# A vision tower with a Mamba block: the scan's last unit in two pieces, and one barrier behind Mamba

## The chip, the cores and the metric

The kernel runs on one Trainium2 chip, on 8 cores. The batch of 64 images is split, 8 images to each core; every core runs the same program on its own images, with no exchange between cores. A core has TensorE (PE in the profile, with its weight loads as PEld), VectorE (DVE), ScalarE (ACT), GpSimd (POOL) and SyncE (SP, which issues the DMAs here). They run side by side and wait for each other through semaphores. The metric is the time of the slowest core in microseconds (us), as the median over runs.

## The reference, cut to what matters

A tower of blocks on [64, 36, 192] tokens: a tokenizer of convolutions, a Mamba block in both directions, a routed attention with an MLP, rotary attention, and a mixture of experts. The change lies in Mamba and at its end. Cut to that:

```python
def _mamba(h, in_w, conv_w, conv_b, xproj_w, dt_w, dt_b, A_log, Dp, out_w):
    u, z = jnp.split(h @ in_w.T, 2, axis=-1)          # 384 channels each
    ...
    u = jax.nn.silu(uc)                               # after a causal convolution
    ...                                               # delta, Bm, Cm from u
    def step(hst, ins):
        d_t, B_t, C_t, u_t = ins
        dA = jnp.exp(d_t[..., None] * A)
        hst = dA * hst + (d_t * u_t)[..., None] * B_t[:, None, :]
        y = jnp.einsum('bds,bs->bd', hst, C_t)        # sum over 16 states
        return (hst, y)
    ...
    y = ys.transpose(1, 0, 2) + u * Dp
    y = y * jax.nn.silu(z)                            # the gate
    return y @ out_w.T
fwd = _mamba(h, *params)
bwd = jnp.flip(_mamba(jnp.flip(h, 1), *params), 1)
return x + 0.5 * (fwd + bwd)
```

## The kernel before

A core holds its 8 images of 36 positions as 288 tokens (TOK) in the free dimension. The 384 channels of Mamba are three groups (DT) of 128 partitions, so a tile of one state is 128 x 864 (YCOLS = 3 x 288). There are 2 directions x 16 states = 32 units, numbered 0 to 31. For each unit:

- ACT writes the decays (exp) into `hs` in PSUM or into a tile of its own (`decays`).
- POOL multiplies du by the row of B (`bu`), or PE turns such a product back from another layout (units in TURNED_UNITS).
- DVE runs the recurrence as one TENSOR_TENSOR_SCAN over all 864 columns (`scan`, line 1351). The columns of an image's first position have a decay of zero, so images and channel groups don't mix.
- DVE multiplies the states by the row of C (`times_c`, line 1359), or POOL does it for the units in POOLED_UNITS.
- PE adds the product to `ps_y` with a matmul by the identity (`add`, line 1072). A bank of PSUM has 512 fp32 columns, so each sum is a matmul of 512 and one of 352 columns. In the trace an fp32 matmul is two passes, each with a weight load.

Units 30 and 31 are neither turned nor pooled. Behind unit 31 DVE multiplies each channel group of `ps_y` by the gate (`mb_y`, line 1415, three products of 288 columns): group 0 waits for `half_summed`, which the 512-column matmul of unit 31 raises, groups 1 and 2 for `sum_done`, the end of the whole sum. PE projects each group as it comes (line 1131), nine matmuls in three token tiles, and DVE adds the result into the residual R (line 1419).

Each engine's program is written out by hand in the order of its queue. At the end of the tokenizer and of Mamba stands `give_back`: a barrier of all engines (line 168), the clearing of that part's semaphores on POOL (line 169), and a second barrier (line 170). The next part then takes the same semaphores again. Behind Mamba comes the layer normalization `fln`: its statistics, three TENSOR_SCALARs and others on DVE (lines 769 to 785), a square root on ACT behind a table load (line 799), a warm-up of PE with 12 matmuls that nobody reads (line 147), then transposes (line 832). Beside it POOL fills some tiles of the next part (`fat_vb`, `fat_ctxT`, lines 1446 and 1448, and rows of ones in `ffn_norm` and `ffn_mix`, line 1728).

Of the kernel before, what the change touches and what calls it, by code (L numbers as in the profile page):

```python
# [23 lines left out]
ALU = mybir.AluOpType  # L24
# [16 lines left out]
TOK = IMGS * POS  # L41
P = 128
BANK = 512
# [31 lines left out]
DT = D_INNER // P  # L75
# [4 lines left out]
RING = 4  # L80
HS_RING = 2
ROW_RING = 8
C_LAG = 3
LATE_FROM = 6


POOL_LAG = 3
# [62 lines left out]
class Mem:  # L150


    def __init__(self, nc, ctx, tag, taken=None):
        self.nc, self.ctx, self.tag, self.taken = nc, ctx, tag, [] if taken is None else taken

# [4 lines left out]
        return self.ctx.enter_context(self.nc.psum_tensor(f"{self.tag}_{name}", shape, F32))  # L160

    def sem(self, name):
        self.taken.append(self.nc.alloc_semaphore(name=f"{self.tag}_{name}"))
        return self.taken[-1]

    def give_back(self):

        self.nc.all_engine_barrier()
        self.nc.clear_and_free_semaphores(self.taken)
        self.nc.all_engine_barrier()  # L170

    def sems(self, names):
        return [self.sem(n) for n in names.split()]
# [682 lines left out]
def mamba(nc, weights, R, ident, bcD, later_weights, diags):  # L856
# [7 lines left out]
    with ExitStack() as ctx:  # L864
        m = Mem(nc, ctx, "mb")
# [18 lines left out]
        bu = [m.sb(f"bu{v}", [P, DT, TOK]) for v in range(RING)]  # L884
        prod = [m.sb(f"prod{v}", [P, DT, TOK]) for v in range(2)]
        kept, prod_p = ([m.sb(f"{n}{v}", [P, DT, TOK]) for v in range(KEPT_RING)] for n in ("kept", "prod_p"))
        b_row, c_row = ([m.sb(f"{n}{v}", [P, TOK]) for v in range(ROW_RING)] for n in ("b_row", "c_row"))
# [27 lines left out]
        def flat(t):  # L915
            return t[:].rearrange("p d t -> p (d t)")
# [13 lines left out]
        def pieces(k):  # L930
# [2 lines left out]
            edge = min(b, (a // BANK + 1) * BANK)  # L933
            return [(x, z) for x, z in ((a, edge), (edge, b)) if x < z]

        def slot(n):

            at = BANK % TP if n in turned else 0
            return hs[n % HS_RING][:, at:at + YCOLS]
# [41 lines left out]
        def _(pe):  # L981
# [87 lines left out]
            def add(x, n):  # L1069
                for at in range(0, YCOLS, BANK):  # L1070
                    at_cols = slice(at, min(at + BANK, YCOLS))
                    last = pe.matmul(ps_y[:, at_cols], ident[:], flat(x)[:, at_cols], start=n == 0, stop=n == UNITS - 1)  # L1072
                    if n == UNITS - 1 and at == 0:
                        last.then_inc(half_summed, 1)
                return last

            def total(n):
                i = own.index(n)
                pe.wait_ge(c_done, i + 1)
                add(prod[i % 2], n).then_inc(sum_done, 1)  # L1080

            def total_pooled(n):
                i = pooled.index(n)
# [20 lines left out]
            for n in range(UNITS):  # L1104
                for d in range(2):
                    for t in range(TILES):
                        if n == TURN_AT[d][t]:
                            turn_du(d, t)
                if n == 3:
                    xproj(1)  # L1110
                if n == 6:
                    dt_(1)
                if n == 8:
                    skips(1)
                if n - POOL_LAG in pooled:
                    total_pooled(n - POOL_LAG)
                if n + HS_RING in turned:
                    turn_back(n + HS_RING)
                if n == UNITS - 1:
                    for late in range(UNITS - POOL_LAG, UNITS - 1):  # L1120
                        if late in pooled:
                            total_pooled(late)
                if n in own:
                    total(n)
                if n == 0:
                    skips(0)
# [180 lines left out]
        def _(dve):  # L1307
# [45 lines left out]
            def times_c(n):  # L1353
# [3 lines left out]
                if i >= 2:  # L1357
                    dve.wait_ge(sum_done, i - 1)
                dve.tensor_tensor(prod[i % 2][:], slot(n).rearrange("p (k t) -> p k t", t=TOK),  # L1359
                                  c_row[n % ROW_RING][:].unsqueeze(1).to_broadcast([P, DT, TOK]), ALU.mult).then_inc(c_done, 1)  # L1360

            def own_conv(k):

                o, x = by_image(u[0][:, k, :]), by_image(u_pre[:, k, :])
                dve.wait_ge(u_copied[k], 1)
                for j in range(KS):
                    to, of, tap = o[:, :, j:POS], x[:, :, 0:POS - j], W["taps"][:, k, KS - 1 - j:KS - j]
                    if j == 0:
                        dve.tensor_scalar(to, of, tap, None, ALU.mult).then_inc(tap_done, 1)
                    else:  # L1370
                        dve.wait_ge(tap_done, j)
                        dve.scalar_tensor_tensor(out=to, in0=of, scalar=tap, in1=to, op0=ALU.mult, op1=ALU.add
                                                 ).then_inc(tap_done, 1)
# [24 lines left out]
                    dve.wait_ge(bu_done, 1)  # L1398
                last = dve.tensor_tensor_scan(hs[0][:, k * TOK:(k + 1) * TOK], kept[1][:, k, :], bu[0][:, k, :], 0.0, ALU.mult, ALU.add)
            last.then_inc(scan_done, 1)  # L1400
            for n in range(UNITS):
                if n > 0:
                    scan(n)
                if n in own:
                    times_c(n)
                if n == 10:
                    other_steps()
            dve.wait_ge(sum_p_done, len(pooled))
            dve.wait_ge(z_done, 1)
            for k in range(DT):  # L1410
# [6 lines left out]
            for t in range(TILES):  # L1417
                dve.wait_ge(out_mm, t + 1)
                dve.scalar_tensor_tensor(out=R[:, t, :], in0=out_banks[t][0:TP, 0:D], scalar=0.5, in1=R[:, t, :],
                                         op0=ALU.mult, op1=ALU.add).then_inc(out_added, 1)  # L1420
        m.give_back()


class Operands:
# [936 lines left out]


def tower(nc, A, tokens):
    offD = nc.dram_tensor("offset_scratch", [IMGS, OFF_CH, POS], F32).ap()
    bcD = nc.dram_tensor("bc_scratch", [2, 2 * N_STATE, TOK], F32).ap()
    scD = nc.dram_tensor("score_scratch", [1, TOK], F32).ap()
# [158 lines left out]
```

## Time and profile before

| | |
|---|---|
| median of 3 runs | 320.94 us (320.36 to 321.6) |
| profiled execution, its own time | 318.57 us |
| its span on the slowest core (core 7) | 317.2 us (312.7 to 317.2 over the cores) |
| PE busy | 285.9 us, 90% of the span |
| DVE busy | 229.1 us, 72% |
| ACT busy | 183.9 us, 58% |
| POOL busy | 131.7 us, 42% |

A busy engine is not a bounding one by itself: matmuls are pipelined and shares are means over stages. What bounds a stage is read from the chain of work that ended last and from what ends the idle time there. Times in the rows are microseconds from the start of the span unless marked ns.

### The profile page before, as it was taken

Reading aid. Unit: us, or ns where it says so; the run is one execution under the profiler, and the core shown is the slowest. Engines: PE = TensorE matmul, PEld = TensorE weight load, DVE = VectorE, ACT = ScalarE, POOL = GpSimd, SP = SyncE. Lnnn points to the kernel's source line nnn. Section 1 sums busy time; section 2 is a strip of 40 time slices with the busy share of each in tenths; the row PEclk is TensorE's granted clock in tenths of the full one; section 3 lists DMA queues with packets and bytes.
Section 4 is the critical chain, followed back from the end, with each engine's and each line's share of the span. In section 5 each row is a group of like instructions: output and inputs, shape, how many; then the busy total and the mean of one; then the engine's idle time right before and its main releaser. Section 6 shows DMA issues by size and latency. Waiting matters only on the chain. (4 is left out here: it accounts for less than half of the span.)

```text
span 317.2 us, 4645 instructions; the slowest of 8 cores (312.7 to 317.2 us)
## 1 busy us (share of the span) xinstructions
PE 285.9 (90%) x1641; PEld 207.0 (65%) x1641; DVE 229.1 (72%) x371; ACT 183.9 (58%) x380; POOL 131.7 (42%) x90
## 2 busy tenths in 40 slices
PE   8998899999689899896988798799989899999897
PEld 7455568677676675453544444677879677898576
DVE  0869899993142588999999996678730578538873
ACT  2868996720026659896899852395343276344330
POOL 0000389650010399969999990271140071002100
PEclk9979999999979579998899999999999999979999
DMA  6945891000000779949668900000000000000000
GB/s 131 209 96 144 196 227 37 26 26 22 0 0 7 73 201 227 259 86 168 155 83 225 250 7 0 1 2 2 1 2 0 0 2 0 2 2 1 1 2 28
DMA packets 18001, 23.01 MB, mean 73 GB/s; under 512 B 4452, under 2 KB 15953, under 8 KB 17882
## 3 DMA queue, kind: packets, MB, share of 16 engines
q1 hardware_dynamic: 17978, 22.72, 32.3%
q8 instruction: 13, 0.21, 0.3%
q14 instruction: 10, 0.08, 0.1%
HBM read 22.37 MB, written 0.33 MB: 72 GB/s over the span
## 5 line engine op out<-in xcount | busy, mean ns | idle before, releaser
L1301 POOL TENSOR_TENSOR mb_bu<-mb_du,mb_b_row 128x864 f32<-128x864 f32 x23 | 47.0, 2062 | 0.8 <-DMA mb_b_row<-bc_scratch 0.8
L438 PE MATMUL tok_ring<-tok_wts,tok_stem_pt 120*96 120x288 f32 (+1 forms) x160 | 42.3, 415 | 3.3 <-DVE tok_wts L702 1.8
L618 POOL TENSOR_TENSOR tok_wts<-tok_wts,tok_coords_b 96x576 f32<-96x576 f32 x7 | 20.9, 2994 | 41.7 <-DVE tok_wts L696 41.7
L438 PEld LDWEIGHTS tok_ring<-tok_wts,tok_stem_pt 120*96 120x96 f32 (+1 forms) x160 | 25.6, 165 | 17.1 <-issue 2.5
L1205 ACT ACTIVATE mb_hs<-mb_delta,mb_a_neg 128x288 f32<-128x288 f32 x69 | 30.9, 491 | 9.5 <-DVE mb_prod L1359 6.3
L1283 POOL TENSOR_TENSOR mb_prod_p<-mb_kept,mb_c_row 128x864 f32<-128x864 f32 x15 | 30.3, 2025 | 3.3 <-DVE mb_kept L1351 3.1
L1072 PE MATMUL mb_ps_y<-mb_prod,ident 128*128 128x512 f32 (+1 forms) x68 | 28.4, 540 | 1.8 <-DVE mb_prod L1359 1.7
L1072 PE MATMUL mb_ps_y<-mb_prod_p,ident 128*128 128x512 f32 (+1 forms) x60 | 25.7, 559 | 0.0
L555 ACT ACTIVATE tok_wts<-tok_coords_b,tok_pix_xy 120x576 f32<-120x576 f32 x35 | 24.9, 780 | 0.0
L1351 DVE TENSOR_TENSOR_SCAN mb_hs<-mb_hs,mb_bu 128x864 f32<-128x864 f32 x12 | 23.4, 1948 | 1.2 <-ACT mb_hs L1205 1.2
L702 DVE TENSOR_TENSOR tok_wts<-tok_wts,tok_coords_b 120x1152 f32<-120x1152 f32 (+2 forms) x12 | 23.1, 1921 | 0.4
L1351 DVE TENSOR_TENSOR_SCAN mb_kept<-mb_hs,mb_bu 128x864 f32<-128x864 f32 x11 | 21.4, 1943 | 0.7 <-ACT mb_hs L1205 0.7
L1072 PEld LDWEIGHTS mb_ps_y<-mb_prod,ident 128*128 128x128 f32 x68 | 12.1, 193 | 13.6 <-issue 9.5
L2151 PE MATMUL exp_ps<-exp_feat,w_exp_w 64*128 64x288 f32 x144 | 18.8, 409 | 1.1 <-DVE exp_hh L2319 1.1
L1359 DVE TENSOR_TENSOR mb_prod<-mb_hs,mb_c_row 128x864 f32<-128x864 f32 x17 | 18.0, 1057 | 0.6
L1072 PEld LDWEIGHTS mb_ps_y<-mb_prod_p,ident 128*128 128x128 f32 x60 | 11.6, 199 | 10.2 <-issue 7.7
L696 DVE TENSOR_SCALAR tok_wts<-tok_wts 120x1152 f32<-120x1152 f32 (+2 forms) x14 | 16.2, 1155 | 2.4 <-ACT tok_wts L555 2.4
L2151 PEld LDWEIGHTS exp_ps<-exp_feat,w_exp_w 64*128 64x128 f32 x144 | 14.5, 187 | 5.0 <-DVE exp_hh L2319 2.0
L2210 POOL TENSOR_TENSOR exp_gated<-exp_hh,exp_sg 128x288 f32<-128x288 f32 (+1 forms) x4 | 3.2, 792 | 33.5 <-ACT exp_sg L2223 29.8
L562 ACT ACTIVATE tok_sampled<-tok_ring 96x288 f32<-96x288 f32 x16 | 6.5, 408 | 17.9 <-PE tok_ring L438 17.9
L478 PE MATMUL tok_ps_dcn<-tok_w_dcn,tok_sampled 96*96 96x192 f32 x96 | 16.1, 326 | 0.6 <-ACT tok_sampled L562 0.6
L478 PEld LDWEIGHTS tok_ps_dcn<-tok_w_dcn,tok_sampled 96*96 96x96 f32 x96 | 15.4, 163 | 1.2 <-issue 1.0
(362 smaller groups left out, 611.6 us busy)
## 6 DMA issues: line engine op xcount, KB each, us to landing
mb_c_row<-bc_scratch SPq DMA_DIRECT2D x32, 144.0 KB, 7.0
tok_coords_b<-offset_scratch SPq DMA_DIRECT2D x7, 540.0 KB, 11.1
mb_b_row<-bc_scratch SPq DMA_DIRECT2D x24, 144.0 KB, 7.2
w_exp_w<-in_e_w SPq DMA_DIRECT2D x6, 384.0 KB
tok_w_dcn<-in_dcn_w SPq DMA_DIRECT2D x1, 1152.0 KB, 8.9
w_mlp_w<-in_ffn_w SPq DMA_DIRECT2D x2, 576.0 KB
tok_patches<-in_patches SPq DMA_DIRECT2D x6, 168.0 KB, 4.3
w_inp_w<-in_in_w SPq DMA_DIRECT2D x1, 576.0 KB
```

The source lines that it names most:

```text
L438: return pe.matmul(ps_smp[n % 2][h][:, 0:HALF_SMP], stem_pt[0:rows, n, k, :], wts[n % HAT_RING][0:rows, k, h * HALF_SMP:(h + 1) * HALF_SMP ...
L478: last = pe.matmul(ps_dcn[:, 0:D], sampled[:, k, t * TP:(t + 1) * TP], w_dcn[:, k, :], start=k == 0, stop=k == TAPS - 1)
L555: last = act.activation(y.rearrange("p (h s) -> p h s", h=2) if n == 0 else y, src, ACT.Abs, bias=pix_xy[:, 1 + k:2 + k])
L618: pool.tensor_tensor(w, w, coords_b[0:PT_LAST, n, 1, :], ALU.mult).then_inc(wts_last, 1)
L702: dve.tensor_tensor(w, w, coords_b[:, n, 1, :].unsqueeze(1).to_broadcast([PT, b - a, SMP]), ALU.mult).then_inc(wts_done, 1)
L1072: last = pe.matmul(ps_y[:, at_cols], ident[:], flat(x)[:, at_cols], start=n == 0, stop=n == UNITS - 1)
L1205: last = act.activation(out, (delta, delta1)[d][:, k, :], ACT.Exp, scale=a_neg[:, k, s:s + 1])
L1283: pool.tensor_tensor(prod_p[i % KEPT_RING][:], kept[i % KEPT_RING][:], c_row[n % ROW_RING][:].unsqueeze(1).to_broadcast([P, DT, TOK]), ALU ...
L1301: pool.tensor_tensor(bu[i % RING][:], du[d][:], b_row[i % ROW_RING][:].unsqueeze(1).to_broadcast([P, DT, TOK]), ALU.mult).then_inc(bu_done, 1)
L1351: dve.tensor_tensor_scan(o, a, x, 0.0, ALU.mult, ALU.add).then_inc(scan_done, 1)
L1359: dve.tensor_tensor(prod[i % 2][:], slot(n).rearrange("p (k t) -> p k t", t=TOK), c_row[n % ROW_RING][:].unsqueeze(1).to_broadcast([P, DT, ...
L2151: last = pe.matmul(bank[g][0:rows(q), 0:TOK], lhs, featT[half, c, :], start=c == 0, stop=c == THIRDS - 1)
```

## The change

1. Unit 31 is taken in two pieces of columns, 0 to 576 (channel groups 0 and 1) and 576 to 864 (group 2). DVE scans and multiplies the first piece, then scans and multiplies the second (`last_part`). PE sums the first piece as 512 and 64 columns and raises `half_summed` after the 512, then sums the 288 columns of the second (`total_last`). The gate products stand behind both pieces on DVE and wait for the same semaphores as before.
2. Behind Mamba `give_back_later` takes the place of `give_back`: 80 unused semaphores are set aside, then come one barrier and the clear on POOL. The parts behind it take their semaphores from those 80 first, so they don't wait for the clear. The tokenizer keeps its two barriers.

```diff
+SPARE = 80
...
     def sem(self, name):
-        self.taken.append(self.nc.alloc_semaphore(name=f"{self.tag}_{name}"))
+        self.taken.append(Mem.unused.pop() if Mem.unused else self.nc.alloc_semaphore(name=f"{self.tag}_{name}"))
         return self.taken[-1]
...
+    def give_back_later(self, count):
+
+        Mem.unused.extend([self.nc.alloc_semaphore(name=f"spare_{i}") for i in range(count)])
+        self.nc.all_engine_barrier()
+        self.nc.clear_and_free_semaphores(self.taken)
...
+        def last_parts():
+
+            return [slice(0, (DT - 1) * TOK), slice((DT - 1) * TOK, YCOLS)]
...
+            def total_last():
+
+                i = own.index(UNITS - 1)
+                for h, cols_ in enumerate(last_parts()):
+                    pe.wait_ge(c_done, i + 1 + h)
+                    for at in range(0, YCOLS, BANK):
+                        a, b = max(at, cols_.start), min(at + BANK, cols_.stop)
+                        if a < b:
+                            last = pe.matmul(ps_y[:, a:b], ident[:], flat(prod[i % 2])[:, a:b], start=False, stop=b in (BANK, YCOLS))
+                            if h == 0 and at == 0:
+                                last.then_inc(half_summed, 1)
+                last.then_inc(sum_done, 1)
...
-                if n in own:
+                if n == UNITS - 1:
+                    total_last()
+                elif n in own:
                     total(n)
...
+            def last_part(h):
+
+                n = UNITS - 1
+                i, v, at = own.index(n), plain.index(n) % RING, last_parts()[h]
+                if h == 0:
+                    dve.wait_ge(decay_done, UNITS)
+                    dve.wait_ge(bu_done, plain.index(n) + 1)
+                    dve.wait_ge(c_in[n % ROW_RING], 16 * (n // ROW_RING + 1))
+                    dve.wait_ge(sum_done, i - 1)
+                o = slot(n)[:, at]
+                dve.tensor_tensor_scan(o[:, ::-1], o[:, ::-1], flat(bu[v])[:, at][:, ::-1], 0.0, ALU.mult, ALU.add
+                                       ).then_inc(scan_done, 1)
+                dve.wait_ge(scan_done, n + 1 + h)
+                k = slice(at.start // TOK, at.stop // TOK)
+                dve.tensor_tensor(prod[i % 2][:, k, :], o.rearrange("p (k t) -> p k t", t=TOK),
+                                  c_row[n % ROW_RING][:].unsqueeze(1).to_broadcast([P, k.stop - k.start, TOK]), ALU.mult
+                                  ).then_inc(c_done, 1)
...
-            for n in range(UNITS):
+            for n in range(UNITS - 1):
                 if n > 0:
                     scan(n)
                 if n in own:
                     times_c(n)
                 if n == 10:
                     other_steps()
+            for h in range(2):
+                last_part(h)
...
-        m.give_back()
+        m.give_back_later(SPARE)
```

DVE's queue at the end of Mamba, from unit 30's scan on, before (the scan stands as SCALAR_TENSOR_TENSOR with `mb_hs<-mb_hs,mb_bu`):

```order
L1351 SCALAR_TENSOR_TENSOR mb_hs<-mb_hs,mb_bu 128x864
L1359 TENSOR_TENSOR mb_prod<-mb_hs,mb_c_row 128x864
L1351 SCALAR_TENSOR_TENSOR mb_hs<-mb_hs,mb_bu 128x864
L1359 TENSOR_TENSOR mb_prod<-mb_hs,mb_c_row 128x864
L1415 TENSOR_TENSOR mb_y<-mb_ps_y,mb_z_gate 128x288 x3
L1419 SCALAR_TENSOR_TENSOR R<-mb_free,R 96x192 x2
L1419 SCALAR_TENSOR_TENSOR R<-mb_hs,R 96x192
```

The same place on DVE after the change:

```order
L1377 SCALAR_TENSOR_TENSOR mb_hs<-mb_hs,mb_bu 128x864
L1385 TENSOR_TENSOR mb_prod<-mb_hs,mb_c_row 128x864
L1398 SCALAR_TENSOR_TENSOR mb_hs<-mb_hs,mb_bu 128x576
L1402 TENSOR_TENSOR mb_prod<-mb_hs,mb_c_row 128x576
L1398 SCALAR_TENSOR_TENSOR mb_hs<-mb_hs,mb_bu 128x288
L1402 TENSOR_TENSOR mb_prod<-mb_hs,mb_c_row 128x288
L1461 TENSOR_TENSOR mb_y<-mb_ps_y,mb_z_gate 128x288 x3
L1465 SCALAR_TENSOR_TENSOR R<-mb_free,R 96x192 x2
L1465 SCALAR_TENSOR_TENSOR R<-mb_hs,R 96x192
```

Unit 31 is four instructions where it was two; nothing else in the row has moved.

PE's queue at the same place, from unit 30's sum on, before (`mb_ps_y` is the sum, `mb_y` feeds the output projection):

```order
L1072 MATMUL mb_ps_y<-mb_prod,ident 128x512
L1072 MATMUL mb_ps_y<-mb_prod,ident 128x352
L1072 MATMUL mb_ps_y<-mb_prod,ident 128x512
L1072 MATMUL mb_ps_y<-mb_prod,ident 128x352
L1131 MATMUL mb_free<-w_outp_w,mb_y 96x192 x2
L1131 MATMUL mb_hs<-w_outp_w,mb_y 96x192
```

And after:

```order
L1085 MATMUL mb_ps_y<-mb_prod,ident 128x512
L1085 MATMUL mb_ps_y<-mb_prod,ident 128x352
L1101 MATMUL mb_ps_y<-mb_prod,ident 128x512
L1101 MATMUL mb_ps_y<-mb_prod,ident 128x64
L1101 MATMUL mb_ps_y<-mb_prod,ident 128x288
L1157 MATMUL mb_free<-w_outp_w,mb_y 96x192 x2
L1157 MATMUL mb_hs<-w_outp_w,mb_y 96x192
```

The 352 columns of unit 31's second matmul are now 64 and 288, with a wait for the second product between them. The barrier that goes is no row of these lists; POOL, ACT and SP issue the same instructions in the same order as before.

## Rows read from the trace of the kernel before

**Rows 1.** The page: the span, and the chain's shares by engine.

```profile
span 317.2 us, 4645 instructions; the slowest of 8 cores (312.7 to 317.2 us)
...
PE 30%; DVE 3%; ACT 2%; issue 1%; DVEq 0%
```

**Rows 2.** The chain that ended last, its beginning: start, duration, what.

```profile
201.17 2.83 PE fln_ps_t L147 x24
204.00 0.61 PE fln_ps_t L832 x6
```

**Rows 3.** Timeline of DVE, units 30, 31 and after: start, duration, what [idle before].

```profile
190.51 1.06 DVE L1359 TENSOR_TENSOR mb_prod<-mb_hs,mb_c_row 128x864 f32<-128x864 f32 x1
191.49 1.95 DVE L1351 TENSOR_TENSOR_SCAN mb_hs<-mb_hs,mb_bu 128x864 f32<-128x864 f32 x1
193.47 1.06 DVE L1359 TENSOR_TENSOR mb_prod<-mb_hs,mb_c_row 128x864 f32<-128x864 f32 x1
195.85 1.31 DVE L1415 TENSOR_TENSOR mb_y<-mb_ps_y,mb_z_gate 128x288 f32<-128x288 f32 x3 [1.32 <-PE mb_ps_y L1072]
...
199.63 0.35 DVE L1419 SCALAR_TENSOR_TENSOR R<-mb_hs,R 96x192 f32<-96x192 f32 x1
201.17 0.88 DVE L769 BATCH_NORM_STATS2 fln_stats<-R 96x6 f32<-96x192 f32 x3 [1.19 <-PEq L170]
```

**Rows 4.** Timeline of PE, unit 31's sum and the output projection.

```profile
194.59 1.72 PE L1072 MATMUL mb_ps_y<-mb_prod,ident 128*128 128x512 f32 x4 [1.24 <-DVE mb_prod L1359]
196.45 0.86 PE L1131 MATMUL mb_free<-w_outp_w,mb_y 128*96 128x192 f32 x4
...
199.10 0.49 PE L1131 MATMUL mb_hs<-w_outp_w,mb_y 128*96 128x192 f32 x2
```

**Rows 5.** Two lines of DVE: count, ns least/median/most, first and last start.

```profile
L1399 DVE TENSOR_TENSOR_SCAN mb_hs<-mb_kept,mb_bu x3: 742/767/2514, 110.1 to 111.4; 128x288 f32<-128x288 f32 x3
```
```profile
L1415 DVE TENSOR_TENSOR mb_y<-mb_ps_y,mb_z_gate x3: 446/457/458, 195.8 to 196.7; 128x288 f32<-128x288 f32 x3
```

**Rows 6.** The barriers' lines 168 to 170, after the tokenizer and after Mamba.

```profile
L168 DVEq EVENT_SEMAPHORE  x2: 21/21/21, 86.7 to 200.2; - x2
L169 POOLq EVENT_SEMAPHORE_RANGE_CLEAR  x2: 312/362/413, 86.9 to 200.4; - x2
L170 DVEq EVENT_SEMAPHORE  x2: 21/21/21, 87.4 to 201.1; - x2
```

**Rows 7.** SP's own waits from 186 to 206: total, times, longest.

```profile
SPq L170 <- PEq L170: 0.8, 1, 0.8
```

**Rows 8.** Timeline of all engines behind the barriers.

```profile
201.13 0.47 POOL L1446 MEMSET fat_vb<- 108x128 f32 x2 [10.85 <-POOLq L170]
...
201.66 0.57 POOL L1448 MEMSET fat_ctxT<- 32x576 f32 x1
...
202.29 0.33 POOL L1728 MEMSET ffn_norm<- 1x288 f32 x1
202.30 0.35 DVE L776 TENSOR_SCALAR fln_var<-fln_mv 96x3 f32<-96x3 f32 x1
...
203.23 0.95 DVE L785 TENSOR_SCALAR fln_x<-R,fln_mv,fln_r 96x192 f32<-96x192 f32 x3
```

**Rows 9.** Line 776 in the normalization before Mamba.

```profile
L776 DVE TENSOR_SCALAR mln_var<-mln_mv x1: 167/167/167, 88.7 to 88.7; 96x3 f32<-96x3 f32 x1
```

**Rows 10.** Timeline of POOL from 107 to 115.

```profile
110.80 4.93 POOL L1301 TENSOR_TENSOR mb_bu<-mb_du,mb_b_row 128x864 f32<-128x864 f32 x2 [0.75 <-DMA mb_b_row<-bc_scratch]
```

**Rows 11.** Windows, core 7 (last: core 1): stretch, length, PE PEld DVE ACT POOL busy, clock, DMA.

```profile
104.60:114.90 10.30, 9.32 (x24) 6.75 (x23) 8.06 (x13) 5.41 (x13) 6.41 (x5) 0.50 0.73 114
...
278.00:282.10 4.10, 3.51 (x39) 3.35 (x39) 0.91 (x5) 2.59 (x6) 0.00 (x0) 1.00 0.00 0
282.10:285.60 3.50, 3.50 (x18) 3.46 (x16) 1.79 (x10) 0.89 (x2) 0.00 (x0) 0.51 0.02 5
```
```profile
202.60:317.10 114.50, 106.07 (x837) 87.50 (x837) 74.05 (x199) 53.92 (x121) 23.94 (x30) 1.00 0.01 3
```

More of the change, by code:

```diff
@@ L150 @@
 class Mem:
+    unused = []
     def __init__(self, nc, ctx, tag, taken=None):
@@ L1071, in add @@
                     at_cols = slice(at, min(at + BANK, YCOLS))
-                    last = pe.matmul(ps_y[:, at_cols], ident[:], flat(x)[:, at_cols], start=n == 0, stop=n == UNITS - 1)
-                    if n == UNITS - 1 and at == 0:
-                        last.then_inc(half_summed, 1)
+                    last = pe.matmul(ps_y[:, at_cols], ident[:], flat(x)[:, at_cols], start=n == 0, stop=False)
                 return last
@@ L2363, in tower @@
 def tower(nc, A, tokens):
+    Mem.unused.clear()
     offD = nc.dram_tensor("offset_scratch", [IMGS, OFF_CH, POS], F32).ap()
```

## The prediction

> **What bounds the kernel now.** I began with the page: the span is 317.2 us, and the chain of work that ended last is TensorE (PE) for 30% of the span, VectorE (DVE) for 3% and ScalarE (ACT) for 2%, with no DMA in it [rows 1]. Each core runs the same program by itself, so a microsecond taken off the path of every core is one off the metric. In order of time the chain begins with PE's warm-up at 201.17 us, right behind the barriers after Mamba [rows 2]. So whatever starts it earlier moves all of it, and the question is only what sets 201.17.
>
> For that I read the timeline of DVE and of PE over the last units of Mamba. DVE runs scan and product in turn without a gap until unit 31: scan at 191.49 for 1.95, product at 193.47 for 1.06, ending 194.53. Then it stands still for 1.32 until the sum of the first 512 columns is there; three gate products follow from 195.85, and the last add into R ends at 199.63 + 0.35 = 199.98 [rows 3]. PE waits 1.24 for that product, starts unit 31's sum at 194.59, and after the first gate product it runs the output projection back to back, 18 passes from 196.45 to 199.59 [rows 4]. These 3.14 us are more than the two gate products still to come, so the end of Mamba hangs on when gate product 0 starts. Last come the barriers: DVE is idle for 1.19 from 199.98 to 201.17 [rows 3].
>
> **The change, part one: unit 31 in two pieces.** One scan and one product over 864 columns become a scan and a product over 576 and then over 288. Prices of DVE instructions: a scan takes 1.95 over 864 columns [rows 3] and 0.742 to 0.767 over 288 where nothing disturbs it [rows 5], so 1.35 over 576 (midway, as 576 is). A product takes 1.06 over 864 [rows 3]; a 288-column one with one operand in PSUM and one in SBUF takes 0.46 [rows 5]; so 0.76 over 576. From a scan to the product that waits for it 0.03 pass (191.49 + 1.95 to 193.47); a scan that waits for nothing starts 0.08 before the product ahead of it ends (190.51 + 1.06 against 191.49) [rows 3].
>
> - First piece: 191.49 + 1.35 + 0.03 + 0.76 = 193.63.
> - Second piece: scan from 193.55 to 194.30, product from 194.33 to 194.79. The four instructions cost DVE 0.26 more than the two.
> - PE starts a sum 0.06 after the product ends (194.53 to 194.59) and gate product 0 starts 1.26 after that (195.85) [rows 3, 4]. From 193.63 this gives 193.69 and 194.95. DVE is done with its second piece at 194.79, so the wait moved under that piece and 0.16 of it is left.
>
> Gate product 0 thus starts at 194.95 instead of 195.85: **0.90 earlier**. What could be late next? PE's sum of the last 288 columns: it can start at 194.85, has one third of the 864 columns that now take 1.72 [rows 4], and even with the tail of a pass it is over by 195.6. Gate product 1 then starts at 195.6 and ends at about 196.05, product 2 at 196.5 (three take 1.31 [rows 3]). PE begins the projection at 195.55, needs 1.05 for each third, and so asks for gate product 1 at 196.6. It is there. The one added matmul of 64 columns (two passes) falls into the time in which PE waits for the second piece. The wait for an old sum, which now stands ahead of the first scan and could hold all of DVE's queue, asks for unit 29's; the product of unit 31 waits for the same one today without idle time ahead of it [rows 3], and PE has only unit 30's left by then. Bounds of this part: DVE's own chain allows gate product 0 at 194.8 at best (1.05 gained); with 0.1 more for each of the two scans 0.75 is left.
>
> **Part two: one barrier.** The first barrier lets DVE go at 200.2, the second at 201.1; between them GpSimd (POOL) clears the semaphores, which takes 413 ns alone [rows 6], and SP shows a wait of 0.8 for the second [rows 7]. DVE's first instruction comes about 0.1 behind the second release (201.17 [rows 3] behind 201.1). With one barrier it would come 0.1 behind 200.2, at 200.30: **0.87 earlier**, between SP's 0.8 and the 0.9 of the two releases as they are rounded. PE's warm-up and ACT's table load stand behind the same release and move as much. The clear itself stays, but only POOL stands behind it.
>
> **The price of that: POOL against DVE.** POOL's five memsets no longer start with the rest. Its clear ends at 200.4 + 0.41 = 200.8 [rows 6], so its first memset comes near 200.9, 0.2 earlier than now, while DVE's normalization moves by 0.87. Do they touch? They do today: the first small TENSOR_SCALAR of this normalization, at 202.30, takes 0.35, while POOL runs a memset from 202.29 [rows 8]; in the normalization before Mamba, with POOL idle, the same instruction takes 0.167 [rows 9]. This costs up to 0.18 now, and I reckon 0.12 on the path, as the next small one overlaps it. After the change (times with part two alone) it would stand at 201.43, and the memset that takes 0.57 at 201.46: a tie, closer than these rows resolve. If DVE is first, the 0.12 is won back, of which I count half, since the warm-up then holds PE until its end at 204.00 [rows 2]. If the memset is first, DVE waits for up to 0.57 and ends about 0.25 later than in step. Further on, the three instructions that write x (203.23 now [rows 8], then from 202.24) meet the memset of 202.29, which then runs from 202.09 for 0.33, and the one behind it, for up to 0.19 each. So this term lies between a gain of 0.06 and a loss of 0.5. I take a **loss of 0.10**: DVE comes first in the tie by a hair, and one of the later meetings costs about what today's does.
>
> The Trainium skill ("SBUF — State Buffer", section on who interferes with whom) says that a VectorE instruction in a two-port mode, as tensor_scalar can be, and a GpSimd instruction exclude each other for the whole instruction, by issue order. By that rule the worse branch would hold in full wherever a memset is issued first, and the sum would be 1.3 rather than 1.7. The trace agrees as far as today's 0.35 against 0.17 goes.
>
> **Sum.** 0.90 + 0.87 - 0.10 = 1.67 us. Against the profiled execution that is 318.57 to 316.9 (its span 317.2 to 315.5). Its time is 2.4 below the median of the runs, 320.94; the stretch that changes is the same in all of them, so I take the same 1.67 off: 319.27, or 0.52% less. A measurement of this kernel can tell about 0.5% from no change, 1.6 us: the forecast sits on that edge.
>
> **The rivals.**
> - *The memsets cost 0.3 to 0.5.* For it: 0.35 against 0.17 [rows 8, 9]. Against it: the tie leans to DVE. With 0.45 lost the gain is 0.90 + 0.87 - 0.45 = 1.3: 319.6. Chance 17%.
> - *The second barrier's time turns into another wait*, such as engines held while the clear runs. For it: the clear is 0.41 of the 0.87 [rows 6]. Against it: it stands on POOL alone. Gain 1.67 - 0.5 = 1.2 or less: 319.8. Chance 6%.
> - *The small scan is slow.* One of the three 288-column scans took 2.51 us [rows 5]. It ran from 111.4 on, beside two POOL products that fill 110.80 to 115.73 [rows 10]; in unit 31 POOL has been idle since 190.3 (10.85 before its memset at 201.13 [rows 8]). If it held here, the second piece would end 1.75 later, gate product 0 would start at 196.55, and 0.70 would be lost where 0.90 was to be won: 320.94 + 0.70 - 0.87 + 0.10 = 320.9. Chance 3%.
> - *The clock takes it back.* On core 7 the granted clock falls to 0.51, the lower of its two levels (1.2 GHz, not 2.4), from 282.1 to 285.6, behind a stretch in which PE was busy for 3.51 of 4.10; core 1 has 1.00 all the way and takes 114.5 from its release to the end [rows 11], where core 7 takes 317.2 - 201.1 = 116.1 [rows 1, 6]. So such a stretch costs 1.6. Where it falls depends on how the program lies in time, and the shift changes that. One more on the slowest core: 320.9, chance 10%. One fewer: 317.7, chance 4%.
> - *Slower.* The clock drops in the chain behind Mamba for longer, as it did from 104.6 to 114.9 at 0.50 [rows 11]. At half clock each microsecond holds back half a microsecond of PE-bound work, so 10.3 cost 5.1, and 320.94 - 1.67 + 5.1 = 324.4. It ends slower by over 0.5% from 6.5 us at half clock on (1.67 + 1.60 over one half). Against it: core 1 stays at 1.00 from its release to its end [rows 11], and the change shortens PE's two idle gaps at the end of Mamba. Chance 4%.
>
> **How the numbers follow.** The forecast case (gain 1.3 to 2.1) has 56%, of which about four fifths lie past 1.6. With the case of one clock stretch fewer and a little of the milder rivals, faster by over 0.5% has 51%. The rest of the forecast case, the memsets, the barrier, the slow scan and the clock stretch give 45% for within 0.5%. Slower has 4%. The range goes down to 318.2 (all bounds on the good side, and a part of the clock case) and up to 321.0, which takes in the slow scan and one clock stretch; it leaves out the long clock drop and a fall below 318.2.
>
> **What the changed profile would show.** Scans of about 1.35 and 0.75 and products of 0.76 and 0.46; DVE idle before gate product 0 for about 0.15 instead of 1.32; gate product 0 about 3.45 after the scan of unit 31 begins, instead of 4.36; 18 projection passes without a gap; one barrier, with DVE idle for about 0.32 instead of 1.19 behind the last add; memsets beginning 0.6 after PE's warm-up. The first TENSOR_SCALAR behind it tells the term I am least sure of: 0.17 if DVE was first, over 0.5 if the memset was. The prediction is wrong if gate product 0 still waits over 0.5 for its sum, if something other than the release starts the warm-up, or if the stretch from the release to the end is longer than now at an equal clock.

## The result, and the profile after

The changed kernel takes 319.29 us (median of 19 runs, 317.93 to 321.6) and the kernel before 320.2 (19 runs). The ratio is 0.9967, 95% interval 0.9951 to 0.9983: 1.06 us less, between 0.54 and 1.57. I had forecast 319.3 and a gain of 0.52%. It is 0.33%: faster, since the interval leaves out 1, but inside the half per cent that I had called no change. In some runs the cores of one die (0 to 3, or 4 to 7) run longer than the others at a lower clock; those runs are in the medians, but in no ratio and no mean here or below.

The page of the changed kernel, with the chain's shares by engine:

```profile
span 317.3 us, 4640 instructions; the slowest of 8 cores (313.9 to 317.3 us)
...
PE 32%; DVE 2%; ACT 2%; issue 1%; DVEq 0%
```

Its profiled execution took 318.61 us, and the one of before 318.57: the two spans show no gain at all (317.3 against 317.2 in [rows 1]). So the place of the change has to be read by itself. The timeline of core 1, all engines, over unit 31 and what follows (start, duration, what, idle before):

```profile
190.26 1.06 DVE L1385 TENSOR_TENSOR mb_prod<-mb_hs,mb_c_row 128x864 f32<-128x864 f32 x1
191.23 1.35 DVE L1398 TENSOR_TENSOR_SCAN mb_hs<-mb_hs,mb_bu 128x576 f32<-128x576 f32 x1
192.62 0.76 DVE L1402 TENSOR_TENSOR mb_prod<-mb_hs,mb_c_row 128x576 f32<-128x576 f32 x1
193.30 0.75 DVE L1398 TENSOR_TENSOR_SCAN mb_hs<-mb_hs,mb_bu 128x288 f32<-128x288 f32 x1
193.43 1.92 PE L1101 MATMUL mb_ps_y<-mb_prod,ident 128*128 128x512 f32 x6
194.08 0.46 DVE L1402 TENSOR_TENSOR mb_prod<-mb_hs,mb_c_row 128x288 f32<-128x288 f32 x1
194.69 0.46 DVE L1461 TENSOR_TENSOR mb_y<-mb_ps_y,mb_z_gate 128x288 f32<-128x288 f32 x1 [0.15 <-PE mb_ps_y L1101]
195.30 0.86 PE L1157 MATMUL mb_free<-w_outp_w,mb_y 128*96 128x192 f32 x4
195.38 0.82 DVE L1461 TENSOR_TENSOR mb_y<-mb_ps_y,mb_z_gate 128x288 f32<-128x288 f32 x2 [0.23 <-PE mb_ps_y L1101]
...
197.95 0.49 PE L1157 MATMUL mb_hs<-w_outp_w,mb_y 128*96 128x192 f32 x2
198.47 0.35 DVE L1465 SCALAR_TENSOR_TENSOR R<-mb_hs,R 96x192 f32<-96x192 f32 x1
199.12 1.28 ACT L808 ACT_TABLE_LOAD   x1 [7.08 <-PEq L178]
199.16 0.88 DVE L778 BATCH_NORM_STATS2 fln_stats<-R 96x6 f32<-96x192 f32 x3 [0.33 <-PEq L178]
...
199.75 0.47 POOL L1492 MEMSET fat_vb<- 108x128 f32 x2 [9.05 <-POOLq L178]
200.27 0.57 POOL L1494 MEMSET fat_ctxT<- 32x576 f32 x1
200.28 0.59 DVE L785 TENSOR_SCALAR fln_var<-fln_mv 96x3 f32<-96x3 f32 x1
...
200.90 0.33 POOL L1774 MEMSET ffn_norm<- 1x288 f32 x1
201.18 0.34 POOL L1774 MEMSET ffn_mix<- 1x288 f32 x1
201.46 0.95 DVE L794 TENSOR_SCALAR fln_x<-R,fln_mv,fln_r 96x192 f32<-96x192 f32 x3
202.84 0.59 ACT L820 ACTIVATE ffn_norm<-fln_ps_t,w_fln_gb 96x288 f32<-96x288 f32 x1 [1.72 <-PE fln_ps_t L841]
```

Read it from the start of unit 31's scan. Gate product 0 comes 194.69 - 191.23 = 3.46 behind it, where it was 195.85 - 191.49 = 4.36 [rows 3]: 0.90 gained. From the last add into R to DVE's next instruction it is 0.33 idle, where it was 1.19 [rows 3]: 0.86, or 0.87 before rounding. The small TENSOR_SCALAR takes 0.59, where it was 0.35 [rows 8], right beside a memset that starts 0.01 ahead of it. On all eight cores these three read alike, within 0.01 us.

The chain that ended last begins at the same place as in [rows 2]:

```profile
199.16 2.83 PE fln_ps_t L148 x24
201.99 0.85 PE fln_ps_t L841 x6
```

The warm-up takes the same 2.83, but the six transposes behind it take 0.85 and not 0.61: they now wait for x. ACT's write of `ffn_norm` follows their end, so it comes 201.99 + 0.85 - 199.16 = 3.68 behind the release, where it was 204.00 + 0.61 - 201.17 = 3.44: 0.24 lost. On the path the change gains 0.90 + 0.87 - 0.24 = **1.53 us**, on every core.

From there to the end nothing was edited, but the clock differs. Windows of core 1 (stretch, length, then PE, PEld, DVE, ACT and POOL busy, granted clock, DMA):

```profile
199.10:280.00 80.90, 76.01 (x621) 63.12 (x623) 50.84 (x131) 43.16 (x97) 20.73 (x26) 1.00 0.01 1
280.00:283.40 3.40, 3.40 (x18) 3.40 (x16) 1.82 (x11) 1.11 (x3) 0.00 (x0) 0.51 0.00 0
283.40:290.10 6.70, 6.70 (x57) 6.09 (x55) 5.16 (x15) 3.84 (x7) 0.79 (x1) 1.00 0.01 4
290.10:305.30 15.20, 14.42 (x93) 9.85 (x92) 10.42 (x28) 4.28 (x11) 2.37 (x3) 0.81 0.00 1
```

There is the half-clock stretch of [rows 11] (1.2 GHz where 2.4 is full), and behind it 15.2 us at 0.81, a level that the trace of before doesn't have. From the start of the experts (the first write of `exp_feat`) to the end, over the traces of both kernels, cores without the half-clock stretch and with at most 3.8 us at 0.81 take 36.7 to 36.9; those with the half-clock stretch 38.4 to 38.5, which is 1.65 more; cores 0, 2 and 3, with 15 us at 0.81 alone, take 38.7 to 38.9, which is 2.0 more; core 1 has both and takes 40.27. Core 1's span is therefore no measure of the change.

### The profile page after: what moved, and what is told of

Its sections match the earlier page's. It is cut to its first block and busy times, and to the rows that moved or that the text cites. A ratio compares the mean times of both kernels' runs of the same rounds, so it can differ in the third digit from the quotient of the medians.

```text
span 317.3 us, 4640 instructions; the slowest of 8 cores (313.9 to 317.3 us)
## 1 busy us (share of the span) xinstructions
PE 289.0 (91%) x1643; PEld 209.2 (66%) x1643; DVE 231.8 (73%) x373; ACT 184.0 (58%) x380; POOL 132.3 (42%) x90
## 5 line engine op out<-in xcount | busy, mean ns | idle before, releaser
L447 PE MATMUL tok_ring<-tok_wts,tok_stem_pt 120*96 120x288 f32 (+1 forms) x160 | 41.3, 409 | 3.5 <-DVE tok_wts L711 1.9
L2197 PE MATMUL exp_ps<-exp_feat,w_exp_w 64*128 64x288 f32 x144 | 20.9, 445 | 0.8 <-DVE exp_hh L2365 0.8
L1377 DVE TENSOR_TENSOR_SCAN mb_hs<-mb_hs,mb_bu 128x864 f32<-128x864 f32 x11 | 21.4, 1945 | 0.0
L2197 PEld LDWEIGHTS exp_ps<-exp_feat,w_exp_w 64*128 64x128 f32 x144 | 15.9, 205 | 5.2 <-DVE exp_hh L2365 1.5
L1385 DVE TENSOR_TENSOR mb_prod<-mb_hs,mb_c_row 128x864 f32<-128x864 f32 x16 | 16.9, 1058 | 0.5
```

Source lines behind the costliest of these rows:

```text
L447: return pe.matmul(ps_smp[n % 2][h][:, 0:HALF_SMP], stem_pt[0:rows, n, k, :], wts[n % HAT_RING][0:rows, k, h * HALF_SMP:(h + 1) * HALF_SMP ...
L1377: dve.tensor_tensor_scan(o, a, x, 0.0, ALU.mult, ALU.add).then_inc(scan_done, 1)
L2197: last = pe.matmul(bank[g][0:rows(q), 0:TOK], lhs, featT[half, c, :], start=c == 0, stop=c == THIRDS - 1)
```

## Experiments

The kernels were run in three groups, each with the kernel before beside it, and ratios are to the kernel before of the same group. The record gives chip 12 for the first and the second group and chip 9 for the third, so whether the first two differ by the chip or by the hour is open. "Mean core" and "slowest core" are spans averaged over the runs; the time is the slowest core's span and 1.3 us around it. A "late" core is one that comes late to gate product 0. Where I say of how many cores something holds, it was read on each of the eight cores of a run's one profiled execution.

### First group: each part alone, and both kernels again

The kernel before took 319.84 here (35 runs; the others had 12 each), mean core 316.64, slowest 318.35. The kernel before again, with no edit, as the scale of what a measurement says:

> The kernel before, unchanged, as a second program beside itself: what a measurement here tells from no change, and a second trace of before. Theory (the change gains 0.90 by the pieces and 0.87 by the barrier and gives 0.24 back to POOL's memsets; the 0.81 stretch of the granted clock seen near 290 to 305 us in the profile of the changed kernel has nothing to do with the change): ratio 1.000 within 0.002, and stretches at 0.81 can show in this trace too. Rival (the change itself brings that stretch): no stretch at 0.81 on any of its cores.

Measured 320.07, ratio 1.0009 (0.9982 to 1.0036). No 0.81 stretch in its trace, a half-clock stretch near 280 on one core of eight. Of its cores those come last that were already late at Mamba's end; core 2 is the slowest, 318.6 us, and keeps the full clock there:

```profile
core 2: 318.6 us, clock 0.963
```

```profile
278.00:282.00 4.00, 3.62 (x33) 3.51 (x33) 2.84 (x14) 1.53 (x5) 0.00 (x0) 1.00 0.00 0
282.00:290.00 8.00, 7.41 (x67) 7.04 (x68) 4.80 (x21) 4.07 (x9) 0.00 (x0) 1.00 0.01 2
```

The pieces alone:

```diff
-        m.give_back_later(SPARE)
+        m.give_back()
```

> Unit 31 in two pieces, but both barriers kept. Theory: gate product 0 starts 3.46 us after unit 31's first scan (4.36 before), the release of the second barrier comes 0.90 earlier, the first small TENSOR_SCALAR of the normalization takes 0.35 as before, and the time falls by 0.9 us, 0.28%. Rival (what the pieces gain is lost later): the release comes 0.9 earlier and the time stays.

Measured 318.97, ratio 0.9983 (0.9959 to 1.0007). Timeline of DVE, core 7:

```profile
193.71 1.35 DVE L1398 TENSOR_TENSOR_SCAN mb_hs<-mb_hs,mb_bu 128x576 f32<-128x576 f32 x1
...
197.18 0.46 DVE L1461 TENSOR_TENSOR mb_y<-mb_ps_y,mb_z_gate 128x288 f32<-128x288 f32 x1 [0.15 <-PE mb_ps_y L1101]
...
202.49 0.88 DVE L778 BATCH_NORM_STATS2 fln_stats<-R 96x6 f32<-96x192 f32 x3 [1.18 <-PEq L173]
...
203.62 0.35 DVE L785 TENSOR_SCALAR fln_var<-fln_mv 96x3 f32<-96x3 f32 x1
```

The 0.90 of the pieces is here whole (197.18 - 193.71 = 3.47), the two barriers keep their 1.18, and the TENSOR_SCALAR stays at 0.35. The mean core comes down by 1.04, the slowest by 0.53. Seven cores of eight have the half-clock stretch near 280.

The barrier alone:

```diff
-        m.give_back()
+        m.give_back_later(SPARE)
```

(In the kernel before, with the new method and the line in `sem` that takes a spare semaphore.)

> One barrier, unit 31 in one piece. Theory: DVE is idle for 0.33 us behind the last add instead of 1.19, the first small TENSOR_SCALAR takes 0.60 instead of 0.35, ACT's write of ffn_norm starts 3.79 after the release instead of 3.56, and the time falls by 0.87 - 0.24 = 0.63 us, 0.20%. Rival (the memsets' place costs more than the barrier gives): no gain, or a loss.

Measured 318.48, ratio 0.9967 (0.9939 to 0.9994). Timeline of DVE and POOL, core 6:

```profile
195.97 1.32 DVE L1424 TENSOR_TENSOR mb_y<-mb_ps_y,mb_z_gate 128x288 f32<-128x288 f32 x3 [1.32 <-PE mb_ps_y L1081]
...
200.42 0.36 DVE L778 BATCH_NORM_STATS2 fln_stats<-R 96x6 f32<-96x192 f32 x1 [0.32 <-PEq L178]
...
201.54 0.57 POOL L1457 MEMSET fat_ctxT<- 32x576 f32 x1
201.55 0.59 DVE L785 TENSOR_SCALAR fln_var<-fln_mv 96x3 f32<-96x3 f32 x1
```

The idle stretches of 1.32 stay, the one of 1.19 is 0.32, and the tie with the memset is lost exactly as in the changed kernel. On all cores gate product 0 to `ffn_norm` takes 8.14 us and not 8.78: 0.64 gained, which is 0.87 less 0.24 to within 0.01. So the memset's price belongs to the barrier alone, and the two parts add up (0.90 + 0.64 = 1.54). The mean core comes down by 0.98 and the slowest by 0.92, so here both fall alike. Four cores of eight have the half-clock stretch near 280, and the two latest, 1 and 3, don't. Windows of core 1:

```profile
279.00:283.00 4.00, 3.41 (x38) 3.25 (x39) 0.90 (x4) 2.43 (x5) 0.00 (x0) 1.00 0.00 0
283.00:287.00 4.00, 4.00 (x37) 3.74 (x35) 3.23 (x15) 1.19 (x3) 0.00 (x0) 1.00 0.01 4
```

PE stands still for 0.59 of 4.00 there, and the clock stays full behind it: that gap alone doesn't bring the stretch.

The changed kernel again, with no edit:

> The changed kernel once more, on the chip of the three others. Theory: the sum of the two halves, 1.53 us or 0.48%, so a ratio of 0.995, and a trace whose granted clock shows a stretch at 0.81 no more often than that of the kernel before. Rival (the change brings the 0.81 stretch): the stretch is here on all cores and not in the trace of before, and the ratio is 0.997 or more.

Measured 319.34, ratio 0.9986 (0.9962 to 1.0009). The ratio that I expected, 0.995, lies outside the interval. There is no 0.81 stretch in this trace, and the gain is no larger than in the first measurement; that speaks against that stretch as what ate it, though only one of the 12 runs has a trace. The spans of its cores:

```profile
core 0: 317.2 us, clock 0.957
core 1: 317.9 us, clock 0.962
...
core 5: 312.7 us, clock 0.973
...
core 7: 318.7 us, clock 0.957
```

Core 5 is the one core without a half-clock stretch near 280. Windows of core 7, the slowest:

```profile
279.60:283.70 4.10, 3.51 (x39) 3.36 (x39) 0.93 (x4) 2.50 (x5) 0.00 (x0) 1.00 0.00 0
283.70:287.10 3.40, 3.40 (x17) 3.40 (x15) 1.69 (x10) 0.89 (x2) 0.00 (x0) 0.50 0.02 5
```

It was late at Mamba's end already (gate product 0 at 197.97) and lost 1.65 more here. Over its runs this kernel's mean core is 1.41 below that of before, its slowest 0.58. This set the question of the rest: does the half-clock stretch meet the late cores more often than it did?

### Second group: the memsets moved, and the stretch near 280 filled

In this group the clock stood at 0.81 for 20 to 33 us at the end of many cores (before: 323.18, 17 runs), and only 6 runs of most kernels were made, 13 of the last. Its times can't tell a fraction of a per cent, and I read no gain from the ratios; its traces tell the steps. First the clear moved behind the five memsets, so that these start with the release:

```diff
-        self.nc.clear_and_free_semaphores(self.taken)
+        Mem.to_clear = self.taken
...
             pool.memset(t[DH:DH + 1, 0, :], 1.0).then_inc(sem, 1)
+    nc.clear_and_free_semaphores(Mem.to_clear)
```

> The changed kernel, with POOL's clear of the semaphores put behind its five memsets instead of ahead of them. Theory (POOL's memsets hold up DVE's TENSOR_SCALARs, and the clear only shifts them): the memsets begin 0.07 us after the release as in the kernel before, the first small TENSOR_SCALAR takes 0.35 again instead of 0.60, ACT writes ffn_norm 3.56 after the release instead of 3.79, so 0.24 us come back. Rival (the clear itself holds up the other engines): ACT's write comes when it did, or the clear's new place shows as a delay of its own.

Measured 320.91, ratio 0.9869 (0.9814 to 0.9925). Timeline behind the release, core 6:

```profile
200.91 0.57 POOL L1494 MEMSET fat_ctxT<- 32x576 f32 x1
...
201.54 0.33 POOL L1774 MEMSET ffn_norm<- 1x288 f32 x1
201.55 0.35 DVE L785 TENSOR_SCALAR fln_var<-fln_mv 96x3 f32<-96x3 f32 x1
```

Then the two memsets of ones behind the normalization as well (POOL: three memsets, the clear, a wait for the third tile of x, the two memsets of ones):

```diff
         ops.prepare(pool)
-        for t, sem in ((normT, ones_set), (mixT, mix_ones)):
-            pool.memset(t[DH:DH + 1, 0, :], 1.0).then_inc(sem, 1)
+    nc.clear_and_free_semaphores(Mem.to_clear)
     norm_done, h_done = layer_norm(...)
+        pool.wait_ge(Mem.normed, TILES)
+        for t, sem in ((normT, ones_set), (mixT, mix_ones)):
+            pool.memset(t[DH:DH + 1, 0, :], 1.0).then_inc(sem, 1)
```

> The changed kernel, with POOL in the order: three memsets of fat_vb and fat_ctxT, clear, wait for the three instructions that write fln_x, the two memsets of ones. Theory: no memset stands beside a TENSOR_SCALAR, the first small one takes 0.17, ACT writes ffn_norm at 3.45 after the release, 0.35 earlier than in the changed kernel, bounded by PE's warm-up by then. Rival (the 0.35 or 0.60 is DVE's own): it takes 0.35 or more here too.

Measured 322.28, ratio 0.9899 (0.9834 to 0.9963). Core 6:

```profile
202.41 0.57 POOL L1495 MEMSET fat_ctxT<- 32x576 f32 x1
202.72 0.29 DVE L782 BATCH_NORM_AGGREGATE fln_mv<-fln_stats 96x2 f32<-96x6 f32 x3
203.04 0.17 DVE L786 TENSOR_SCALAR fln_var<-fln_mv 96x3 f32<-96x3 f32 x1
```

The same instruction on the same operands takes 0.17 with no memset beside it, 0.35 beside one of 0.33, and 0.59 beside one of 0.57. Each time it ends 0.03 behind the memset that started just ahead of it (200.27 + 0.57 = 200.84 and 200.28 + 0.59 = 200.87; 201.54 + 0.33 = 201.87 and 201.90). From the engines' release to `ffn_norm` the path takes 3.46, 3.56 and 3.80 in these three cases, on all eight cores. So the longest costs 0.34 against none, the one of before 0.10. The Trainium skill ("SBUF — State Buffer", section on who interferes with whom) says that of a tensor_scalar in a two-port mode and a GpSimd instruction the second to issue is blocked to the end of the first. The two cases with a memset agree, 0.35 and 0.59 against 0.17; whether this TENSOR_SCALAR is in such a mode, no trace shows. Not every instruction is held: BATCH_NORM_AGGREGATE, which stands beside the 0.57 memset here, takes 0.29 as elsewhere, and the three TENSOR_SCALARs that write x take 0.95 both here, with POOL idle, and in the changed kernel, where the first of them starts at 201.46 and the memset of `ffn_mix` ends at 201.52.

Next a filler: three products of the identity, written nowhere that matters, ahead of the gate in the experts' PE program, where PE stood still for about 0.6 of 4.1 us before the half-clock stretch ([rows 11]: 3.51 busy of 4.10).

```diff
+            warm_up(pe, ps_g, ident, 3)
             gate()
```

In the changed kernel, and then in the kernel before:

> The changed kernel, with three matmuls that nobody reads in PE's wait ahead of the gate of the experts, near 278 us. Theory (the slowest core of the changed kernel is held back because cores that are late by then often meet a half-clock stretch right behind that wait, which costs 1.65 us): no core's granted clock falls to half between 275 and 290, the mean core span falls by about 0.8 us and the slowest core's by 1.2 or more against the changed kernel, and the spread of the core spans, 1.8 us in the changed kernel, falls to about 1.4. Rival (the spread is chance): the time moves by less than the 0.25 that the fillers could cost, either way.

> The kernel before, with the same three matmuls. Theory: its cores lose the half-clock stretch near 280 us too, so the mean core span falls by 0.6 to 0.8 us, but its slowest core gains less, since its late cores rarely had that stretch; the difference of e7 to this run is then the whole 1.53 us of the change in the mean core and in the slowest core alike. Rival (the change itself gains only 1.0 us): e7 and this run differ by 1.0 in both.

Measured 319.39, ratio 0.986 (0.9818 to 0.9903), and 322.34, ratio 0.9954 (0.9926 to 0.9982). In both traces no core has a half-clock stretch between 275 and 290, where cores 0 to 3 of the kernel with the memsets apart, in the same group, have it at 280 to 282. The kernel with the clear last, without a filler, has it on no core either, so in this group alone the absence could be chance. The 0.81 stretch is untouched: in both it stands on cores 4 to 7 for 20 to 33 us. It is another thing than the half-clock stretch, and the filler has no hold on it. Between these two runs the mean core differs by 1.8 ± 0.6, in line with the 1.53 of the path.

### Third group: the filler with and without the change

All four of these ran together (before: 319.35, 35 runs, mean core 316.48, slowest 318.03). First all three edits in one kernel (the change, the memsets and the clear of the second of them, the filler):

> The changed kernel with POOL's fills apart from DVE's TENSOR_SCALARs (as in e6) and with three matmuls in PE's wait ahead of the experts' gate (as in e7): the best version that the runs so far point to. Theory: 1.53 + 0.34 less on every core's own path than before, and no half-clock stretch near 280 us, so the mean core span 2.5 us and the slowest core 2.5 us below before, a ratio of 0.992. Rival (the slowest core is set by chance alone): the ratio is that of the path, 0.994, or above.

Measured 317.48, ratio 0.9934 (0.9906 to 0.9963). The mean core is 2.51 below before, as expected, and the slowest 2.12 ± 0.36 where 2.5 was expected.

> e7 once more, since its chip granted a clock of 0.81 for 30 us near the end on most cores, with or without the change. Theory: as for e7: no half-clock stretch between 275 and 290 on any core; against the changed kernel in the same call the mean core falls by 0.8 us and the slowest core by 1.2 or more. Rival (the spread of the changed kernel's cores is chance): both fall by the same 0.8.

Measured 317.42, ratio 0.9941 (0.9913 to 0.9968).

> e8 once more, for the same reason. Theory: against before, the mean core falls by 0.5 to 0.8 us and the slowest core by less than the mean; e10 is 1.53 us below this run, mean core and slowest core alike. Rival: e10 is only 1.0 below it.

Measured 318.99, ratio 0.9986 (0.9962 to 1.001).

> The changed kernel on the chip of the three others. Theory: the mean core 1.4 to 1.5 us below before, the slowest core only 0.4 to 1.0, and core spans spread wider than in before (1.8 against 1.1 us). Rival (the spread was the chip's): the same spread as before, and both fall by 1.5.

Measured 318.35, ratio 0.9975 (0.9942 to 1.0007). The mean core fell by 2.00 ± 0.19, more than the 1.4 to 1.5 expected and more than the path's 1.53, for which no run gives a reason. The slowest fell by 0.97, and the spread (the standard deviation of a run's eight core spans) is 1.7 against 1.0 in the kernel before, both as expected.

| third group | mean core | slowest core |
|---|---|---|
| before | 316.48 ± 0.07 | 318.03 ± 0.16 |
| changed | 314.48 ± 0.18 | 317.06 ± 0.39 |
| before, filler | 315.87 ± 0.15 | 317.49 ± 0.23 |
| changed, filler | 314.26 ± 0.15 | 316.15 ± 0.25 |
| changed, memsets apart, filler | 313.97 ± 0.12 | 315.91 ± 0.33 |

(± is the standard error over the runs.) With the filler in both, the change takes 1.61 off the mean core and 1.34 ± 0.34 off the slowest: the path's 1.53 arrives within the error. Without it, it takes 2.00 off the mean and 0.97 ± 0.42 off the slowest. Windows of core 2 of the changed kernel with the filler, the slowest of its trace, at the place where the slowest core of the changed kernel's repeat in the first group lost 1.65:

```profile
280.00:284.00 4.00, 4.00 (x44) 3.88 (x44) 1.07 (x4) 2.78 (x6) 0.00 (x0) 1.00 0.00 0
284.00:288.10 4.10, 4.10 (x37) 3.87 (x35) 3.12 (x15) 1.11 (x3) 0.00 (x0) 1.00 0.02 4
```

PE is busy without a break (4.00 of 4.00, where it was 3.51 of 4.10) and the clock stays. Over the traces of the five filled kernels none of 40 cores has a half-clock stretch there. I had expected too much of the filler: it takes 0.22 ± 0.23 off the mean core of the changed kernel (0.8 expected) and 0.91 ± 0.46 off its slowest (1.2 or more). In the kernel before it takes 0.61 off the mean and 0.54 ± 0.28 off the slowest, about the same. The memsets apart bring another 0.29 ± 0.19 and 0.24 ± 0.41 beside the expected 0.34, so the times can't tell the last two rows apart.

## Why the prediction was right or wrong

**The pieces: right.** Scans of 1.35 and 0.75, products of 0.76 and 0.46, 0.15 of idle time ahead of gate product 0, and 3.46 from the scan to it, each as worked out. The wait of gate product 1 for the sum of the last columns came too: it starts 0.69 behind product 0, where 0.65 was worked out (195.6 against 194.95). It costs nothing, since PE starts the projection at 195.30 and asks for product 1 only a third of it later. The projection keeps its 3.14, from 195.30 to 198.44.

**The barrier: right.** 0.87, from the chain's start against the last add; the engines' release no longer contains the clear, and the first memset comes 199.75 - 199.16 = 0.59 behind the warm-up (forecast 0.6). The rival that the time turns into another wait fell: nothing else ends DVE's idle stretch.

**The memsets: mis-sized, and the tie fell the other way.** This is the step "0.10 lost, DVE comes first by a hair". The memset goes first, on every core of every trace with this order (the TENSOR_SCALAR takes 0.58 to 0.60 on each). So the term is 0.24 and not 0.10. It isn't the 0.45 of the rival's sum either: the kernel before already pays for a memset of 0.33 at this place, so only the difference to one of 0.57 is lost, and the later meeting that the prediction priced cost nothing (the writes of x take 0.95 as before). The three traces give the scale: 0, 0.10 and 0.34 of path for a memset of none, 0.33 and 0.57. The rows could not tell this tie: 201.43 against 201.46 came from starts rounded to 0.1. By the letter of the prediction's last sign (a stretch from the release to the end that is longer than now at an equal clock) this term makes it wrong: cores without a clock stretch take about 0.24 longer from the release on.

**From the path to the metric: the step that failed.** I wrote that "a microsecond taken off the path of every core is one off the metric". The path gave 1.53 on every core, and the metric about 1.06 in the first measurement, whose interval just reaches 1.57. The repeats gave less than the path too, 0.58 ± 0.32 in the first group and 0.97 ± 0.42 in the third, each against the kernel before beside it, while the mean core fell by 1.41 ± 0.28 and 2.00 ± 0.19. Weighted by their errors the three gains come to 0.9 ± 0.2. What grew is the distance from a run's mean core to its slowest: it is 1.67 ± 0.08 in 75 runs of the kernel before (first and third group) and 2.60 ± 0.13 in 41 of the changed one (first measurement, first and third group), and each of these sets shows it by itself (1.74 and 1.55 against 2.67, 2.54 and 2.58). The spread of the cores' spans grows from 1.10 to 1.75. The metric is the latest of eight, so what widens the spread takes from the gain.

What widens it is probably the half-clock stretch near 280, the mechanism of my rival "the clock takes it back". I had priced it right (1.6) but treated it as one event on one core with 10%. It is a matter of how often, and of which cores. In two traces of before, 5 of 16 cores have it, and none of the five that come to gate product 0 after 196.5, which are the late ones. In three traces of the changed kernel 12 of 24 have it, and of the five that come there after 195.6 (the same moment, 0.90 earlier) four have it. By themselves 5 of 16 and 12 of 24 could be chance, since from one trace to the next the same changed kernel has it on 2, 7 and 3 cores. The late cores say more, and the two parts alone point the same way: with the barrier alone both late cores are spared, with the pieces alone both have it, and the distance from mean to slowest core grows by 0.03 ± 0.27 with the barrier and by 0.47 ± 0.22 with the pieces. Against it stands the kernel with the clear last: it contains the pieces, and no core of it has the stretch near 280, its two late ones neither.

How far this is shown: that no filled kernel has the stretch in its trace, and that the changed kernel gains from the filler on its slowest core (0.91 ± 0.46), is measured. In the third group the change widens the distance from mean to slowest core by 1.03 ± 0.29 without the filler and by 0.28 ± 0.30 with it. These two differ by 0.75 ± 0.42, which is under twice its error, so that the stretch accounts for the gap is likely and not proven. Why a late core would meet it more often after the change is open. Part of the changed kernel's wider spread may also lie ahead of Mamba's end, where I made no experiment.

**The 0.81 stretch** that is in the first trace of the changed kernel and not in that of before looks like a cost of the change. But both kernels, with the filler, have it in the second group, and no trace of the first or the third group has it, the changed kernel's included.

The predicted median, 319.3, was met, but by luck: from 320.94, the median of the runs that I had, less my 1.67. The kernel before came to 320.2 over 19 runs, and the gain was 1.06. Two errors of 0.7 and 0.6 cancelled.

## What to carry to other kernels

Price a change in two steps: on the path, where rows gave 0.90 and 0.87 to the hundredth (but not the tie with the memset), and then on what is reported; where that is the slowest of eight cores, ask which cores are late and which of them pay for clock stretches, since one trace's slowest core says little. A small DVE instruction that starts just behind a GpSimd memset can be held to the memset's end, so keep fills out of the short chain behind a barrier. Where PE stands still for some tenths of a microsecond ahead of a half-clock stretch, a few dummy products are worth a try: here they cost under 0.1 us of path, and the two fastest kernels had them.

## What the runs showed of the hardware

- A third granted level, 0.81, for 3.6 to 33.6 us near the end. In the trace of the changed kernel it holds all of cores 0 to 3 in the same stretch and none of 4 to 7 (windows of cores 0 and 4):

```profile
core 0: us, PE busy (x) PEld busy (x) DVE busy (x) ACT busy (x) POOL busy (x), PEclk, DMA share, GB/s
295.00:304.00 9.00, 9.00 (x57) 5.97 (x55) 5.18 (x14) 3.12 (x8) 0.79 (x1) 0.81 0.01 3
...
core 4: us, PE busy (x) PEld busy (x) DVE busy (x) ACT busy (x) POOL busy (x), PEclk, DMA share, GB/s
295.00:304.00 9.00, 9.00 (x69) 6.17 (x66) 6.03 (x16) 3.89 (x10) 0.79 (x1) 1.00 0.01 3
```

  57 matmuls pass where 69 do, a ratio of 0.83. The Trainium skill ("TensorE: Matmul & The Clock Gate", section "Seeing it yourself", warning on the peak-current limiter) tells of a state of 13/16 of 2.4 GHz that takes a whole die. This trace agrees in the level and in that it goes by die. Cores 4 to 7 had it for 3.6 to 3.8 us only, ahead of that window. In the fills-apart kernel and both filled kernels of the second group it stands on cores 4 to 7 alone, in the kernel with the clear last on all eight.
- The clear of the semaphores takes 0.41 us on POOL, behind the one barrier as between the two. POOL's first memset starts 0.59 behind PE's warm-up when the clear stands ahead of it, and 0.04 ahead of the warm-up when it doesn't, a difference of 0.63; the other engines start as before.
- The second barrier, with the clear ahead of it, cost 0.87 us from DVE's side, and the one that is left costs 0.33 of idle time.
